# Unread products on TensorE in the last head, the output and the second norm; a new order table and an earlier key convolution in the first head

## The chip, the cores and the metric

The kernel runs as one launch on the 8 cores of a Trainium2 chip. Each core computes its own quarter of one of two sequences, and no core talks to another. The metric is device microseconds of the slowest core. TensorE (PE in the profile) does the matrix products, VectorE (DVE), ScalarE (ACT) and GpSimd (POOL) the elementwise work, and SyncE (SP) issues all transfers. The engines run on their own and meet at semaphores.

## What is computed

One transformer layer: layer norm with modulation, attention by a gated delta rule (16 query and key heads, two value heads for each), a second layer norm, and a mixture of 8 experts with a shared one. Cut to what matters here:

```python
h = _layernorm(x) * (1 + ca) + sa
x = x + ga * attn(h)                 # 16 heads, chunks of 128 tokens here
h = _layernorm(x) * (1 + cb) + sb    # "the second norm"
x = x + gb * ffn(h)

# attn, for one head: project, convolve over 4 taps, silu, then chunk by chunk
v_new = v_i - kcd_i @ state
out_i = (q_i * exp(g_i)) @ state + attn_i @ v_new
state = state * exp(g_last) + k_i.T @ v_new
```

## The kernel before

A core holds 1024 tokens before and including its own 256, in 8 chunks of 128 (c = 0 to 7); only chunks 6 and 7 give output. Three blocks follow each other: the first layer norm with the modulation, the heads, and the second norm with the experts. At the end of a block all engines meet.

The heads are software-pipelined. `ORDER` lists for each engine the steps of one pass, as `name@lag`: in pass i the step works on head i - lag. `program()` unrolls it to a fixed sequence for each engine, and an engine does its steps in that order, waiting on semaphores at each. A head's work is spread over five passes, so up to five heads are in flight, and the last passes hold the last head alone.

The steps that matter here:

- `P.t.half` projects tokens to q, k, v0 and v1 (PE, line 703; ACT copies the result out, lines 932 to 937). `conv.t.j` adds tap j (DVE, line 1171), `silu.t` follows (ACT, line 944). `R` transposes the keys (PE, line 719) and sums their squares (ACT, line 968), `S` sums those of the queries and forms the norms (PE, DVE line 1199, POOL line 1388).
- `last.g` copies the last running sums out of the gate rows `gb`, which a transfer brings (DVE, line 1179). `diff.g` forms differences and masks them (POOL, lines 1409 and 1413), `decay.g` takes the exponential (ACT, line 961), `cols` forms per-token factors from norms and decays (DVE, line 1189), `KK` multiplies keys by keys (PE, line 742; DVE, line 1219).
- `N`, `NB`, `D`, `T`, `X` and `M` store the triangular matrix, invert its 16x16 blocks on DVE, reload them and build the whole inverse on PE in three levels.
- `Ba.c`, `Bb.c`, `Bc.c` are the chain over chunks. `Ba` multiplies the state by the keys (PE, line 814) and DVE makes `R` (line 1272); `Bb` multiplies by the inverse (PE, line 834) and ACT scales it (line 1052); `Bc` gives the state's increment (PE, line 843) and DVE adds it (line 1290). For chunks 6 and 7 PE also does lines 819 and 849, which give the head's output, and ACT and POOL its norm. `Be` applies norm and gate (DVE, line 1309).
- `Z` projects the gate, `O` transposes the head's output, `Y` multiplies it by the output weights (PE, lines 859, 868, 878); DVE adds `Y` to `accT` (line 1320).

`BANK_OF` gives each PE step that passes through the three rotating PSUM banks its bank; a step waits until the step before it in the same bank has been copied out (`fill`, `free`).

The last block: DVE adds the residual (`x_own`, line 1635), `ln_pe`, `ln_act`, `ln_dve` do the second norm in turn (PE means at line 190, DVE, ACT squares, PE variance at line 197, a chain of small DVE steps, PE at line 204, DVE, ACT), PE multiplies by the router's weights (line 1550), DVE picks two experts in a chain of small steps while PE starts on the hidden layer (`hidden`, line 1564), then transposes the router's result (line 1588) and goes on with `combine`, `down` and `hidden` in turn (lines 1571, 1580, 1564).

Of the kernel before, what the change touches and what calls it, by code (L numbers as in the profile page):

```python
# [14 lines left out]
P = 128  # L15
# [3 lines left out]
BATCH, SEQ, DM = 2, 1024, 256  # L19
# [3 lines left out]
KT = DM // P  # L23
# [58 lines left out]
    "act":  # L82
# [4 lines left out]
    "dve":  # L87
# [6 lines left out]
    "pool":  # L94
        "KK.2@2 lower.0@3 lower.1@3 zero.1@2 KK.3@2 zero.0@2 diff.0@1 diff.1@1 X.1.0@2 S@1 X.1.1@2 Bc.6@4 KK.0@1 "
        "KK.1@1 Bc.7@4",
    "sp":
        "N.3@2 NB@2 rows.0@1 rows.1@1 T.0@2 TL.0@2 T.1@2 TL.1@2 wz@3 weights@0 N.1@1 N.0@1 wo@4 N.2@1",
}

BANK_OF = (
# [3 lines left out]

LATER = {}


def key(word):
# [1644 lines left out]
```

## Time and profile before

| | |
|---|---|
| median of the runs shown | 1002.74 us (1002.62 to 1071.06) |
| the profiled execution's own time | 1000.26 us |
| its span, slowest core (core 6) | 998.7 us |
| spans of the eight cores | 982.5 to 998.7 us |
| PE busy | 849.0 us (85% of the span) |
| DVE busy | 780.6 us (78%) |
| ACT busy | 698.3 us (70%) |
| POOL busy | 483.6 us (48%) |
| mean granted TensorE clock, core 6 | 0.931 |

The page divides the span into 40 equal slices of about 25 us. A digit is the share of a slice in tenths: for an engine its busy time, for PEclk the granted TensorE clock. In a timeline row the first number is the start, the second how long the group lasted, `x4` the number of instructions in it, and the bracket the idle time of the engine just before with what ended it. A float32 product stands as two records. Its end is modelled, so that rows of products that follow each other overlap a little; the distance between two starts is the better price.

### The profile page before, as it was taken

What the parts mean: (1) busy time and instruction counts of PE and PEld (TensorE: products, weight loads), DVE (VectorE), ACT (ScalarE), POOL (GpSimd) and SP (SyncE); (2) the same over time, 40 slices, a digit from 0 to 9 for tenths busy, and PEclk for the clock granted to TensorE, in tenths of its full rate; (3) what the DMA queues carried; (4) which work ended last, traced back from release to release, by engine and by line L of the source; (5) the groups of instructions that cost most, each with busy time, mean ns of one, the idle gap of its engine ahead of it and who ended that gap; (6) DMA issues with size and microseconds to landing.
All of it is one profiled execution on the core that took longest, in us unless ns stands there. A gap on an engine that the chain in (4) does not pass through costs nothing. (4 is left out here: it accounts for less than half of the span.)

```text
span 998.7 us, 30251 instructions; the slowest of 8 cores (982.5 to 998.7 us)
## 1 busy us (share of the span) xinstructions
PE 849.0 (85%) x9168; PEld 655.4 (66%) x9168; DVE 780.6 (78%) x1867; ACT 698.3 (70%) x1722; POOL 483.6 (48%) x434
## 2 busy tenths in 40 slices
PE   6827488989898989898989898989898989777498
PEld 3714466767777667777777777677777776654276
DVE  2445988898989988989999989879989898732231
ACT  2324677797979787978797979777979796642131
POOL 5024655555555555555555656555656563210021
PEclk8556697999999999999999999999999999996699
DMA  6013333342434243434243434233434232100510
GB/s 173 1 48 90 48 93 70 78 89 68 90 68 89 67 88 69 91 68 88 68 80 79 89 69 89 68 70 86 80 78 91 68 68 29 33 23 6 174 63 11
DMA packets 229728, 72.29 MB, mean 72 GB/s; under 512 B 174889, under 2 KB 216873, under 8 KB 229572
## 3 DMA queue, kind: packets, MB, share of 16 engines
q1 hardware_dynamic: 229572, 70.36, 31.2%
q8 instruction: 80, 1.31, 0.6%
q14 instruction: 76, 0.62, 0.2%
HBM read 48.96 MB, written 21.36 MB: 70 GB/s over the span
## 5 line engine op out<-in xcount | busy, mean ns | idle before, releaser
L703 PE MATMUL pp<-hT,wq 128*128 128x512 f32 (+1 forms) x448 | 197.6, 578 | 2.2 <-DVE gb L1219 2.2
L1409 POOL TENSOR_TENSOR gb<-gb,columns 128x1024 f32<-128x1024 f32 x32 | 73.8, 2306 | 155.9 <-DVE last_sum L1179 155.9
L1171 DVE SCALAR_TENSOR_TENSOR vT<-raw_v,cw,vT 128x1024 f32<-128x1024 f32 x96 | 132.1, 1377 | 2.3 <-ACT vT L937 2.1
L703 PEld LDWEIGHTS pp<-hT,wq 128*128 128x128 f32 x448 | 86.1, 196 | 72.0 <-issue 67.5
L761 PE MATMUL pp<-T,N 128*128 128x64 f16 x2304 | 84.9, 194 | 32.0 <-DMA T<-block_inverses 24.2
L761 PEld LDWEIGHTS pp<-T,N 128*128 128x128 f16 x2304 | 78.9, 99 | 37.2 <-issue 36.6
L1420 POOL TENSOR_TENSOR N<-gb,N 128x512 f16<-128x512 f32 x64 | 74.5, 1166 | 47.9 <-ACT N L989 46.9
L1052 ACT ACTIVATE yl<-bk,slc 128x128 f32<-128x128 f32 x224 | 70.8, 374 | 35.8 <-PE bk L834 35.8
L795 PE MATMUL tb<-T_transposed,XI 128*128 128x64 f16 x2304 | 93.8, 193 | 1.1 <-ACT TT L1029 0.8
L814 PE MATMUL bk<-S,kT 128*128 128x256 f32 x224 | 73.8, 412 | 14.0 <-DVE S L1290 11.4
L843 PE MATMUL bk<-yl,ktok 128*128 128x256 f32 x224 | 74.7, 416 | 12.0 <-ACT yl L1052 11.1
L795 PEld LDWEIGHTS tb<-T_transposed,XI 128*128 128x128 f16 x2304 | 80.2, 98 | 4.5 <-issue 2.2
L834 PE MATMUL bk<-R,TT 128*128 128x128 f32 x448 | 73.0, 292 | 11.1 <-DVE R L1272 11.1
L1272 DVE SCALAR_TENSOR_TENSOR R<-bk,neg,vs 128x128 f32<-128x128 f32 x224 | 67.7, 344 | 18.6 <-PE bk L814 17.7
L1290 DVE SCALAR_TENSOR_TENSOR S<-S,egl,bk 128x128 f32<-128x128 f32 x192 | 57.7, 342 | 28.1 <-PE bk L843 27.0
L834 PEld LDWEIGHTS bk<-R,TT 128*128 128x128 f32 x448 | 61.6, 196 | 26.4 <-issue 25.6
L1171 DVE SCALAR_TENSOR_TENSOR kT<-raw_k,cw,kT 128x1024 f32<-128x1024 f32 x48 | 71.7, 1494 | 7.3 <-ACT kT L937 7.0
L1219 DVE SCALAR_TENSOR_TENSOR gb<-pp,nsc,gb 128x128 f32<-128x128 f32 x256 | 70.3, 342 | 2.3
L1440 POOL TENSOR_TENSOR XI<-XF,XI 128x512 f16<-128x512 f32 x32 | 46.8, 1464 | 46.8 <-ACT XI L1008 46.8
L792 PE MATMUL ta<-XI,T_transposed 128*128 128x32 f16 (+1 forms) x1536 | 62.6, 185 | 7.3 <-issue 5.9
L792 PEld LDWEIGHTS ta<-XI,T_transposed 128*128 128x128 f16 x1536 | 52.9, 97 | 23.1 <-issue 21.1
L1434 POOL MEMSET T_transposed<- 128x2048 f32 x16 | 28.9, 1806 | 76.9 <-PE tb L795 76.9
(229 smaller groups left out, 2116.9 us busy)
## 6 DMA issues: line engine op xcount, KB each, us to landing
gb<-gate_rows SPq DMA_DIRECT2D x32, 512.0 KB, 4.8
n_rows<-gb SPq DMA_DIRECT2D x64, 256.0 KB, 2.8
wq<-in_wqkv SPq DMA_DIRECT2D x16, 512.0 KB, 3.3
block_inverses<-WH SPq DMA_DIRECT2D x32, 128.0 KB, 2.0
wz<-in_wz SPq DMA_DIRECT2D x16, 256.0 KB, 3.5
wo<-in_wo SPq DMA_DIRECT2D x16, 256.0 KB, 3.5
NB<-n_rows SPq DMA_DIRECT2D x16, 128.0 KB, 3.2
T<-block_inverses SPq DMA_DIRECT2D x128, 16.0 KB, 3.0
```

The lines of the kernel that those rows point to most:

```text
L703: last = mm(ps[:, 0:at.stop - at.start], wq[n % 2][:, kt, co:co + HD], hT[:, kt, at], start=(kt == 0), stop=(kt == KT - 1))
L761: last = mm(ps[:, u * 64:(u + 1) * 64], N16[n % 2][:, z, g * GU + u, :], blocks(T16, size, g, t, 0)[:, u], start=(k == 0 and u == 0), stop ...
L792: last = mm(ta[:, cols], TT16[:, t, g * GU + u, :], blocks(xi, size, 0, z, 0)[:, u, 0:T_PAIRS[l - 1]], **flags)
L795: last = mm(tb[:, cols], xi[:, z, u, :], blocks(TT16, size, g, t, 1)[:, u], **flags)
L814: mm(bk[:, 0:256], kT[n % 3][:, c * CH:(c + 1) * CH], S[n % 2][:], start=True, stop=True).then_inc(s_afull[n % 2], 1)
L834: last = mm((bk0, bk1)[n % 2][:, r * HD:(r + 1) * HD], TT[n % 2][:, 2 * c + r, :], R[n % 2][:, r * HD:(r + 1) * HD] if c > 0 else vs[n % 2 ...
L843: mm((bk0, bk1)[n % 2][:, 256:512], ktok[n % 3][:, c, :], yl[n % 2][:], start=True, stop=True).then_inc(s_sfull[n % 2], 1)
L1052: last = nc.scalar.activation(t[:, r * HD:(r + 1) * HD], (bk0, bk1)[n % 2][:, r * HD:(r + 1) * HD], ACT.Copy, scale=k[n % 4][:, 2 * c + r: ...
L1171: v.scalar_tensor_tensor(x, raw[t][:, k:k + x.shape[1]], w, x, ALU.mult, ALU.add).then_inc(s_conv[t], 1)
L1219: last = v.scalar_tensor_tensor(gb[:, u, :], ps[:, j * CH:(j + 1) * CH], nsc[:, u:u + 1], gb[:, u, :], ALU.mult, ALU.mult)
L1409: g_.tensor_tensor(gb[:, us, :], gb[:, us, :], columns[:, 0, n, us].unsqueeze(2).to_broadcast([P, GU, P]), ALU.subtract).then_inc(s_sub, 1)
L1420: g_.tensor_tensor(N16[n % 2][:, 1, us, :], gb[:, us, :], N16[n % 2][:, 0, us, :], ALU.subtract).then_inc(s_nl, 1)
```

## The change

1. `keep_warm` issues products of 256 float32 columns with the identity as weights and the tokens as moving operand. Nobody reads what they write. In the last head one such product stands ahead of each of `Ba`, `Bb` and `Bc` of chunks 2 to 7 (18 in all), eight ahead of `O` and two ahead of `Y`; in the second norm four, five, four and four stand ahead of the residual's means, the squares, the diagonal and the router (17). All stand ahead of the step's own waits.
2. In the first pass the copy `last.0` moves behind the query and key convolutions, next to `last.1`.
3. The order table and the bank table are new for all passes. Most of the text of the table differs only in where the list of a pass begins; the moves that are left are of a few places each. On PE `KK.2` and `KK.1` trade places and go around `X.1.1`, `Bb.4` goes ahead of `X.2.0`, `M.3.1` ahead of `O`; eight steps change bank. On DVE `Be.6` goes ahead of `X.3.0` and `M.2.1`, `Bc.7` behind `S` and `Bc.2`, `last.0` ahead of the inverse's last step, and `KK.0` ahead of `KK.1`. ACT, POOL and SP follow with moves of like size. The kind and the number of the instructions in a pass stay as they are.

The diff, its order table cut to one line of each engine:

```diff
 ORDER = {
     "pe":
-        "KK.1@1 Ba.3@3 M.1.0@2 Bb.3@3 X.1.1@2 KK.2@1 Bc.3@3 KK.0@1 Ba.4@3 M.1.1@2 X.2.0@2 Bb.4@3 KK.3@1 V.3@2 "
+        "Bc.2@2 KK.2@0 Ba.3@2 M.1.0@1 Bb.3@2 X.1.1@1 Bc.3@2 KK.0@0 KK.1@0 Ba.4@2 M.1.1@1 Bb.4@2 X.2.0@1",
...
     "dve":
-        "M.2.1@1 Be.6@3 Bc.5@2 Be.7@3 D.0@0 D.1@0 D.2@0 D.3@0 Ba.6@2 D.4@0 X.3.1@1 D.5@0 D.6@0 D.7@0 D.8@0 D.9@0 "
+        "KK.1@0 KK.2@0 M.1.1@1 A@0 X.2.0@1 KK.3@0 Bc.4@2 M.2.0@1 X.2.1@1 Ba.5@2 Be.6@3 X.3.0@1 M.2.1@1 Bc.5@2 "
...
 BANK_OF = (
-    "P.k.0:0 P.k.1:2 P.q.0:1 P.v0.0:0 P.v0.1:2 P.v1.0:2 P.v1.1:1 S:2 R.0:1 R.1:0 V.0:0 V.1:1 V.2:2 V.3:0 "
-    "KK.0:1 KK.1:2 KK.2:0 KK.3:2 X.1.0:0 X.1.1:1 X.2.0:1 X.2.1:0 X.3.0:2 X.3.1:1 Z:2 O:0 Y:1"
+    "P.k.0:2 P.k.1:0 P.q.0:1 P.v0.0:0 P.v0.1:1 P.v1.0:2 P.v1.1:2 S:0 R.0:1 R.1:2 V.0:0 V.1:1 V.2:0 V.3:0 "
+    "KK.0:1 KK.1:2 KK.2:0 KK.3:2 X.1.0:0 X.1.1:2 X.2.0:1 X.2.1:0 X.3.0:2 X.3.1:1 Z:2 O:0 Y:1"
 )
-LATER = {}
+LATER = {("last", 0): ("last", 1)}
...
+WARM = {(HQK - 1, (s, c)): 1 for s in ("Ba", "Bb", "Bc") for c in range(2, NCH)}
+WARM.update({(HQK - 1, ("O",)): 8, (HQK - 1, ("Y",)): 2})
+WARM_NORM = {"residual": 4, "squares": 5, "diagonal": 4, "scaled": 4}
...
+        def keep_warm(count, bank, moving):
+            for _ in range(count):
+                nc.tensor.matmul(bank, ident, moving, start=True, stop=True)
+
-        def ln_pe(pe, s, blk, nblk, mean_w, src, xc_sq, diag, ps_mean, ps_var, ready, products=None):
+        def ln_pe(pe, s, blk, nblk, mean_w, src, xc_sq, diag, ps_mean, ps_var, ready, products=None,
+                  warm=lambda at: None):
             for n in range(nblk):
                 ready(n)
...
                 mm.then_inc(s["mean"], 1)
+            warm("squares")
             for n in range(nblk):
                 pe.wait_ge(s["sq"], n + 1)
...
             if products:
                 products()
+            warm("diagonal")
             for n in range(nblk):
                 pe.wait_ge(s["diag"], n + 1)
...
                 def step(n, s):
                     kind = s[0]
+                    keep_warm(WARM.get((n, s), 0), ta[:, 0:OWN], hT[:, 0, 0:OWN])
...
-                ln_pe(pe, s_ln2, OWN, 1, means, x3, xsq, diag, psA, psB, lambda n: pe.wait_ge(s_x1, KT))
+
+                def warm(at):
+                    keep_warm(WARM_NORM[at], psB[:, 3, 0:OWN], hT[:, 0, SEQ - OWN:])
+
+                warm("residual")
+                ln_pe(pe, s_ln2, OWN, 1, means, x3, xsq, diag, psA, psB, lambda n: pe.wait_ge(s_x1, KT), warm=warm)
+                warm("scaled")
                 pe.wait_ge(s_gate, 16)
```

The change adds lines, so that a line of the kernel before stands some 11 to 17 lines further down in the changed one.

**First head, DVE.** `qT` and `kT` are the convolutions of queries and keys, `last_sum` the copy, `sums` the step `S`. Before:

```order
L1171 SCALAR_TENSOR_TENSOR qT<-raw_q,cw,qT 128x256 x2
L1179 COPY last_sum<-gb 128x8
L1171 SCALAR_TENSOR_TENSOR qT<-raw_q,cw,qT 128x256
L1171 SCALAR_TENSOR_TENSOR kT<-raw_k,cw,kT 128x1024 x3
L1179 COPY last_sum<-gb 128x8
L1199 TENSOR_SCALAR sums<-k_sums 128x8
```

And in the changed kernel:

```order
L1182 SCALAR_TENSOR_TENSOR qT<-raw_q,cw,qT 128x256 x3
L1182 SCALAR_TENSOR_TENSOR kT<-raw_k,cw,kT 128x1024 x3
L1190 COPY last_sum<-gb 128x8 x2
L1210 TENSOR_SCALAR sums<-k_sums 128x8
L1211 TENSOR_SCALAR sums<-pp 128x2
```

The first copy has moved behind one query and three key convolutions.

**End of the last head, PE.** The rows run from the last head's `Bb.7` to its `Y`; in between stand `Z` (`wz`), the second product of `Bc.7` (`att`) and `O` (`on`). Before:

```order
L834 MATMUL bk<-R,TT 128x128 x2
L859 MATMUL pp<-wz,hT 128x256 x4
L849 MATMUL bo<-y,att 128x128 x2
L868 MATMUL pp<-identity,on 128x128 x4
L878 MATMUL pp<-onT,wo 128x256 x4
```

And in the changed kernel, where `ta<-hT,identity` is an unread product:

```order
L191 MATMUL ta<-hT,identity 128x256
L845 MATMUL bk<-R,TT 128x128 x2
L870 MATMUL pp<-wz,hT 128x256 x4
L191 MATMUL ta<-hT,identity 128x256
L860 MATMUL bo<-y,att 128x128 x2
L191 MATMUL ta<-hT,identity 128x256 x8
L879 MATMUL pp<-identity,on 128x128 x4
L191 MATMUL ta<-hT,identity 128x256 x2
L889 MATMUL pp<-onT,wo 128x256 x4
```

Single products stand ahead of `Bb.7` and of `Bc.7`, eight ahead of `O`, two ahead of `Y`.

**Any middle head, DVE.** The rows run from `Ba.5` to `Be.7`: `R` is `Ba.5`, `XI` is `X.3.0`, `T` and `T_transposed` are `M.2.1`, `on` is `Be.6` and `Be.7`, `S` is `Bc.5`. Before:

```order
L1272 SCALAR_TENSOR_TENSOR R<-bk,neg,vs 128x128 x2
L1249 TENSOR_TENSOR XI<-pp,XI 64x8x64
L1260 SCALAR_TENSOR_TENSOR T<-ta,T 128x8x32
L1260 SCALAR_TENSOR_TENSOR T_transposed<-tb,T_transposed 128x16x32
L1309 SCALAR_TENSOR_TENSOR on<-o,ff,zs 128x128 x2
L1290 SCALAR_TENSOR_TENSOR S<-S,egl,bk 128x128 x2
```

And in the changed kernel:

```order
L1283 SCALAR_TENSOR_TENSOR R<-bk,neg,vs 128x128 x2
L1320 SCALAR_TENSOR_TENSOR on<-o,ff,zs 128x128 x2
L1260 TENSOR_TENSOR XI<-pp,XI 64x8x64
L1271 SCALAR_TENSOR_TENSOR T<-ta,T 128x8x32
L1271 SCALAR_TENSOR_TENSOR T_transposed<-tb,T_transposed 128x16x32
L1301 SCALAR_TENSOR_TENSOR S<-S,egl,bk 128x128 x2
```

`Be.6` has moved ahead of three instructions.

## Rows read from the trace of the kernel before

**Rows 1.** The page's 40 slices of the span: DVE busy, granted TensorE clock.

```profile
DVE  2445988898989988989999989879989898732231
PEclk8556697999999999999999999999999999996699
```

**Rows 2.** Timeline of core 6, DVE, first and second head.

```profile
62.45 0.17 DVE L1179 COPY last_sum<-gb 128x8 f32<-128x8 f32 x1 [4.60 <-DMA gb<-gate_rows]
62.96 6.34 DVE L1171 SCALAR_TENSOR_TENSOR kT<-raw_k,cw,kT 128x1024 f32<-128x1024 f32 x3
...
77.74 0.17 DVE L1189 TENSOR_SCALAR sc<-strength 128x16 f32<-128x16 f32 x1 [2.10 <-ACT gb L961]
...
105.92 1.27 DVE L1171 SCALAR_TENSOR_TENSOR kT<-raw_k,cw,kT 128x1024 f32<-128x1024 f32 x1
```

**Rows 3.** The same timeline, POOL, first head.

```profile
62.84 1.95 POOL L1409 TENSOR_TENSOR gb<-gb,columns 128x1024 f32<-128x1024 f32 x1 [40.75 <-DVE last_sum L1179]
...
71.67 1.09 POOL L1413 TENSOR_SCALAR_AFFINE_SELECT gb<-gb 128x1024 f32<-128x1024 f32 x1 [0.19 <-POOL gb L1409]
74.52 1.98 POOL L1388 TENSOR_TENSOR norm<-sums,expo 128x10 f32<-128x10 f32 x1 [1.76 <-DVE sums L1200]
```

**Rows 4.** Windows of core 6: busy us of PE, PEld, DVE, ACT, POOL; PEclk, DMA.

```profile
892.00:896.00 4.00, 2.47 (x12) 1.56 (x12) 1.08 (x4) 1.32 (x6) 0.82 (x2) 1.00 0.45 131
896.00:900.00 4.00, 1.57 (x7) 1.07 (x8) 1.16 (x4) 0.62 (x2) 0.42 (x2) 0.88 0.01 2
```

**Rows 5.** Timeline of core 6, PE, the last head's chain to the router's product.

```profile
898.25 0.67 PE L843 MATMUL bk<-yl,ktok 128*128 128x256 f32 x2 [0.87 <-ACT yl L1052]
899.78 1.19 PE L814 MATMUL bk<-S,kT 128*128 128x256 f32 x2 [0.86 <-DVE S L1290]
901.84 1.19 PE L834 MATMUL bk<-R,TT 128*128 128x128 f32 x4 [0.86 <-DVE R L1272]
...
916.74 0.67 PE L843 MATMUL bk<-yl,ktok 128*128 128x256 f32 x2 [0.53 <-ACT y L1052]
...
919.28 1.89 PE L878 MATMUL pp<-onT,wo 128*128 128x256 f32 x8
...
923.18 0.61 PE L849 MATMUL bo<-y,att 128*128 128x128 f32 x4
928.17 1.09 PE L868 MATMUL pp<-identity,on 128*128 128x128 f32 x4 [4.38 <-DVE on L1309]
930.34 3.35 PE L878 MATMUL pp<-onT,wo 128*128 128x256 f32 x8 [1.09 <-ACT onT L1074]
935.84 1.33 PE L190 MATMUL psA<-x_own,means 128*128 128x256 f32 x4 [2.14 <-DVE x_own L1635]
940.11 1.84 PE L197 MATMUL psB<-means,xsq 128*128 128x1 f32 x8 [2.94 <-ACT xsq L210]
944.59 1.19 PE L204 MATMUL psA<-diag,means 128*128 128x256 f32 x2 [2.64 <-DVE diag L250]
947.51 1.85 PE L1550 MATMUL psB<-wgate,hT 128*128 128x8 f32 x8 [1.73 <-ACT hT L222]
```

**Rows 6.** Timeline of core 6, PE: products of one column at the upper clock.

```profile
460.00 0.50 PE L711 MATMUL pp<-ones,raw_q 128*128 128x1 f32 x4
```

**Rows 7.** Timeline of core 6, DVE: start of the last block; the router's last step.

```profile
934.81 0.88 DVE L1635 SCALAR_TENSOR_TENSOR x_own<-accT,mod,x_own 128x256 f32<-128x256 f32 x2 [0.32 <-PEq L483]
...
958.94 0.18 DVE L1671 TENSOR_TENSOR comb<-comb,parts 128x18 f32<-128x18 f32 x1
```

**Rows 8.** The chain that ended last, in order of time: start, us, what.

```profile
960.57 0.23 PE psB L1588 x2
...
963.70 1.73 PE psA L1564 x8
```

**Rows 9.** Waits of PE on core 6 from 180 to 860: total us, times, longest.

```profile
PE pp L761 <- DVE gb L1219: 6.6, 13, 0.6
PE pp L742 <- DVE XF L1244: 6.2, 13, 0.5
```

**Rows 10.** Timeline of core 0, DVE: step `Be.6` of two heads.

```profile
473.05 0.61 DVE L1309 SCALAR_TENSOR_TENSOR on<-o,ff,zs 128x128 f32<-128x128 f32 x2
...
619.12 1.59 DVE L1309 SCALAR_TENSOR_TENSOR on<-o,ff,zs 128x128 f32<-128x128 f32 x2
```

More of the change, by code:

```diff
@@ L77 @@
     "pe":
[4 rows of a table removed]
[4 rows of a table added]
     "act":
[4 rows of a table removed]
[4 rows of a table added]
     "dve":
[6 rows of a table removed]
[5 rows of a table added]
     "pool":
-        "KK.2@2 lower.0@3 lower.1@3 zero.1@2 KK.3@2 zero.0@2 diff.0@1 diff.1@1 X.1.0@2 S@1 X.1.1@2 Bc.6@4 KK.0@1 "
-        "KK.1@1 Bc.7@4",
+        "KK.3@2 zero.0@2 diff.0@1 diff.1@1 X.1.0@2 S@1 X.1.1@2 Bc.6@4 KK.0@1 Bc.7@4 KK.1@1 lower.0@2 KK.2@1 "
+        "lower.1@2 zero.1@1",
     "sp":
-        "N.3@2 NB@2 rows.0@1 rows.1@1 T.0@2 TL.0@2 T.1@2 TL.1@2 wz@3 weights@0 N.1@1 N.0@1 wo@4 N.2@1",
+        "N.2@2 wz@4 N.0@2 N.3@2 NB@2 rows.0@1 rows.1@1 T.0@2 TL.0@2 T.1@2 TL.1@2 wo@4 weights@0 N.1@1",
 }
 BANK_OF = (
-    "P.k.0:0 P.k.1:2 P.q.0:1 P.v0.0:0 P.v0.1:2 P.v1.0:2 P.v1.1:1 S:2 R.0:1 R.1:0 V.0:0 V.1:1 V.2:2 V.3:0 "
-    "KK.0:1 KK.1:2 KK.2:0 KK.3:2 X.1.0:0 X.1.1:1 X.2.0:1 X.2.1:0 X.3.0:2 X.3.1:1 Z:2 O:0 Y:1"
+    "P.k.0:2 P.k.1:0 P.q.0:1 P.v0.0:0 P.v0.1:1 P.v1.0:2 P.v1.1:2 S:0 R.0:1 R.1:2 V.0:0 V.1:1 V.2:0 V.3:0 "
+    "KK.0:1 KK.1:2 KK.2:0 KK.3:2 X.1.0:0 X.1.1:2 X.2.0:1 X.2.1:0 X.3.0:2 X.3.1:1 Z:2 O:0 Y:1"
 )
-LATER = {}
+LATER = {("last", 0): ("last", 1)}
 def key(word):
```

23 rows, old and new, of the table ORDER are left out of this document.

## The prediction

> **What bounds the kernel now.** I read the page's slices first [rows 1]. DVE is busy nine tenths of the time through the middle, and the granted clock is full there; both sink at the two ends. The reader should see three regions: a start in which DVE waits, a dense middle, and a tail in which DVE mostly waits and TensorE's clock is at 6 tenths for two slices, 37 and 38 (898.8 to 948.8 us): a mix of its two levels, 1.2 and 2.4 GHz, with much of the lower.
>
> In the middle a head takes 48.7 us (146.07 us between two `Be.6` three heads apart, [rows 10]). The waits of TensorE for the steps that the new order moves are short: 6.6 us and 6.2 us, each over 13 passes, so about 0.5 us each per pass [rows 9].
>
> The timeline of the first head [rows 2] shows DVE idle for 4.60 us before `last.0`, because the gate rows come by transfer; the query and key convolutions stand behind that copy though they don't need it. When they run, POOL works beside them [rows 3], and three take 6.34 us, 2.11 us each, where one alone takes 1.27 us.
>
> The timeline of the tail [rows 5] and two windows [rows 4] show the clock. With TensorE busy 2.47 of 4 us it is at 1.00; in the next 4 us it is busy 1.57 and the mean falls to 0.88. From there the same kinds of step cost more: `Y` of the head before took 1.89 us, the last one 3.35. Every wait in that tail is for another engine, so TensorE's own time there is on the path.
>
> **The start: -4.9 us.** Once `last.0` no longer leads, the key convolutions begin where the 4.60 us of idle began, at 57.85, and without POOL beside them: one query tap of about half a microsecond, then three times 1.27, so they end near 62.2, before the transfer. `last.0` follows at 62.45 as now, `last.1` right behind instead of after the convolutions. Then POOL sets the end: a difference 1.95, a gap 0.2, a mask 1.09, from 62.84 to 66.1; the second half to 69.3; the norm 1.98 and two short steps to 71.8 [rows 3]. `cols` starts at about 71.8 instead of 77.74, 5.9 us earlier; if a mask takes 0.75 more each time, 4.4. The keys' way to the norms is shorter by the 7.1 us from the old end of the convolutions (62.96 + 6.34 = 69.3) to the new one, so it does not decide. Behind `cols`, `KK` stands in other banks and order, and its fourth part may wait for one more copy, which I put at 0.7 to 1.05 us. That gives 4.9, with 3.7 and 5.9 as bounds (4.4 less 0.7, and 5.9 less nothing). It stays in the sum because the first heads have nothing to lay beside it: DVE's digits there are 4, 4, 5 [rows 1].
>
> **The chain of the last head: -2.8 us.** One step takes 1.53 us at the upper level (898.25 to 899.78) and 2.06 at the lower (899.78 to 901.84) [rows 5]. An unread product takes 0.43 us at the upper level (four take 1.73, [rows 8]). It stands ahead of the step's wait, which is 0.86, so it is covered. With it TensorE would be busy 0.67 + 0.43 of 1.53, 72%, against the 62% of the window that stayed full and the 39% of the one that fell [rows 4]; so I take the clock to hold. From 899.78 to 916.74, where a product takes 0.67 again, lie eight steps: seven of 2.06 and one of 2.5 with `O` of the head before in it. Seven gain 0.53 each, 3.7, and the eighth about 0.4 in its products: -4.1. Three of the eighteen products stand behind other work of TensorE (`Z`, `Y` and the like) and have no wait to hide in: +1.3. The bounds are -4.1 (those hide too) and, if the clock is lost, the rival below.
>
> **The output, the second norm and the router: -4.9 us,** part by part from [rows 5], upper level against lower:
> - eight products, 3.44 us, lie in the 4.38 us wait before `O`; without that cover they would cost 3.44. `O` falls from 1.09 to 0.60 (the same form and count in `Bc.7` at 923.18 took 0.61): -0.5.
> - two, 0.86 us, lie in the 1.09 us wait before `Y`; `Y` falls from 3.35 to 1.89: -1.46.
> - four ahead of the residual's means, 1.72 us, begin with the last block, at about 934.8 [rows 7]; the means start now at 935.84, 1.04 later. So 0.7 sticks out. The means fall from 1.33 to 0.67 + 0.43 = 1.1. Together +0.4.
> - five, 2.15 us, lie in the 2.94 us wait; the variance falls from 1.84 to about 1.0 (four one-column records take 0.50 at the upper level [rows 6], here are eight): -0.8.
> - four, 1.72 us, lie in the 2.64 us wait; the diagonal's product falls from 1.19 to 0.67: -0.5.
> - four, 1.72 us, just fit the 1.73 us wait before the router's product, which falls from 1.85 to about 1.1: -0.75.
> - while DVE picks the experts, TensorE does five groups of `hidden`. They reach from 949.36 (947.51 + 1.85) to 960.57, 11.2 us [rows 5, 8]. At the upper level five take 5 x 1.73 = 8.65 [rows 8]; DVE's chain ends at 959.12, 9.8 after the router's product [rows 7], gains nothing from the clock, and becomes the end: 11.2 to 9.9, -1.3.
>
> The bounds are -5.6 (the residual's 0.7 hides too) and the loss of the rival below.
>
> **The passes of the middle: 0.** The instructions are the same in kind and number; DVE, busy nine tenths, is what a pass takes, and a place gained on one engine is waited out on the next. The gain end is all of the 12.8 us of waits in [rows 9], at which the moves of `KK` and the banks are aimed. The loss end is `Be.6`, which moves ahead of `X.3.0` and `M.2.1`: two of its instructions took 0.61 in one pass and 1.59 in another [rows 10]. If it fell on the long side in each of 14 passes, that is 0.98 x 14 = 13.7 us on the engine that bounds. Both ends have like size and no row says which is nearer, so I take the middle. SP's swap of the gate's and the output's weights I put at nothing too; if one came late, the head would wait on it in each pass, and that is the loss end's kind of case.
>
> That pair of rows is also where a rule bears on the change. The row shows one form at two prices. The Trainium skill, "SBUF — State Buffer", section "Who interferes with whom", says that a DVE instruction with two inputs in SBUF and a GpSimd instruction that reads SBUF exclude each other, and that whichever issues first holds the port for its whole length. The trace agrees as far as 1.59 against 0.61 goes, and as far as the three key convolutions beside POOL go (2.11 against 1.27). By that rule the sum would hold the 13.7 if POOL's instructions lay under `Be.6` in each pass, and nothing if in none.
>
> **The sum.** -4.9 - 2.8 - 4.9 = -12.6 from the profiled execution's 1000.26 us gives 987.7. The median of the runs shown is 2.5 us above that execution, so the forecast is 990.0.
>
> **The rivals.**
> - *The new order shortens every pass.* For it: the waits of [rows 9] are on the steps whose places and banks change. Against it: about 1 us per pass is all there is, and DVE has little idle time to give. With half to all of the 12.8 us: 984 to 977, about 980. Chance 0.20.
> - *`Be.6` falls beside POOL in each pass.* For it: the 1.59 of [rows 10]. Against it: of the two rows the other is short, and before the change the step met both cases too. 990.0 + 13.7 = 1003.7. Chance 0.12.
> - *The products don't hold the clock* (the other side: slower). For it: the products are short bursts, with waits left between them, and in slices 2 to 4 the clock is at 5 or 6 tenths while DVE works 4 to 5 tenths [rows 1]. Against it: the 62% window at 1.00. Each then costs 0.86: in the chain the uncovered three cost 0.43 in the dense stretch and 0.86 twice, 2.15; before `O` eight are 6.9, 2.5 over the wait; before `Y` 1.72, 0.6 over; the residual's four 2.4 over, the squares' five 1.4, the diagonal's 0.8, the router's 1.7. That adds 11.5: 1002.7 - 4.9 + 11.5 = 1009.3. It decides the sign from the point where the added time exceeds the start's 4.9. Chance 0.08.
> - *The start's gain is hidden:* the second head's steps stand behind something else, a projection or a weights' transfer, and meet the dense middle at the same time. For it: TensorE and DVE are shared by both heads within 30 us. Against it: the idle 4.60 and the low digits there. 990.0 + 4.9 = 994.9. Chance 0.10.
> - *The likeliest:* the clock holds, the start gives its part, the passes stay. Chance 0.50, its own range 984 to 997 (the start's 3.7 to 5.9, the chain's and the tail's bounds, and 5 us either way for the passes).
>
> **How the numbers follow.** About 2% is what a measurement of this kernel can tell from no change, so faster means below 982.7 and slower above 1022.8. The first rival gives most of the chance of faster, 0.17 with a little of the likeliest's edge. Slower needs the third rival with the second on top: 0.03. The rest, 0.80, is within 2%. The range takes the likeliest whole, the third part of the first rival that lies nearest, the hidden start and most of the second: 979 to 1005.
>
> **What would show it right or wrong.** In the first head `cols` starts near 72 and not 77.74, with three key convolutions in about 3.8 us that end before the gate rows come. The granted clock stays full through the last slices but for the very end. Two starts of the last head's chain lie 1.53 apart, and none 2.06. `O` starts as long after `Bc.7` as now, 4.99 us, with the eight products in that wait. The means start about 0.7 later after the block's begin than now. The router's transposes wait for DVE and not for `hidden`. Two `Be.6` three heads apart still lie 146 us apart. The forecast falls if a pass is half a microsecond off in either direction (7 us over 14), if the clock drops between bursts of products, or if `cols` starts early and the first chain step of the first head does not.

## The result and the profile after

The changed kernel takes 991.72 us (991.14 to 994.69, four runs) where the kernel before, on the same chip, takes 1002.98: a ratio of 0.9895 with a 95% interval of 0.987 to 0.992. One execution of the kernel before, 1071.06 us, fell in a slower state, which shows in some executions of any kernel here; it counts in the median and not in the ratio. The changed kernel is faster by about 1%, which is less than the 2% from which the prediction speaks of faster. The profiled execution took 991.27 us; its span is 989.7 us on the slowest core (core 3), 975.3 to 989.7 over the eight.

The page's 40 slices, granted TensorE clock, against [rows 1]:

```profile
PEclk8557697999999999999999999999999999999999
```

The two low slices near the end are gone. The windows of core 3 around the last head's lone chain (columns as in [rows 4]) show why:

```profile
896.00:900.00 4.00, 2.71 (x11) 1.49 (x10) 1.22 (x4) 0.63 (x2) 0.00 (x0) 1.00 0.00 0
924.00:930.00 6.00, 4.66 (x22) 3.53 (x21) 1.57 (x3) 0.69 (x1) 0.00 (x0) 1.00 0.01 1
```

TensorE is busy 68% and 78% and the clock stays at 1.00, the upper of its two levels. The chain itself, the output and the second norm in the timeline of TensorE on core 3, against [rows 5]:

```profile
898.39 0.67 PE L825 MATMUL bk<-S,kT 128*128 128x256 f32 x2 [0.43 <-DVE S L1301]
898.90 0.59 PE L191 MATMUL ta<-hT,identity 128*128 128x256 f32 x2
899.93 0.68 PE L845 MATMUL bk<-R,TT 128*128 128x128 f32 x4 [0.43 <-DVE R L1283]
...
918.52 0.61 PE L860 MATMUL bo<-y,att 128*128 128x128 f32 x4
918.96 3.62 PE L191 MATMUL ta<-hT,identity 128*128 128x256 f32 x16
923.51 0.63 PE L879 MATMUL pp<-identity,on 128*128 128x128 f32 x4 [0.92 <-DVE on L1320]
...
925.22 1.96 PE L889 MATMUL pp<-onT,wo 128*128 128x256 f32 x8 [0.23 <-ACT onT L1085]
928.30 1.97 PE L191 MATMUL psB<-hT,identity 128*128 128x256 f32 x8 [1.12 <-PEq L493]
930.11 1.03 PE L198 MATMUL psA<-x_own,means 128*128 128x256 f32 x4
...
934.08 1.02 PE L206 MATMUL psB<-means,xsq 128*128 128x1 f32 x8 [0.78 <-ACT xsq L220]
...
937.74 0.67 PE L214 MATMUL psA<-diag,means 128*128 128x256 f32 x2 [0.81 <-DVE diag L260]
...
940.14 1.03 PE L1567 MATMUL psB<-wgate,hT 128*128 128x8 f32 x8
...
946.13 1.10 PE L1581 MATMUL psA<-hT,wg 128*128 128x256 f32 x4 [1.40 <-ACT up L1628]
...
951.38 0.38 PE L1605 MATMUL psB<-identity,parts 128*27 128x128 f32 x2
```

The chain's wait of 0.86 us has become 0.43: a product sits in the other half. `O` starts 4.99 us after `Bc.7` (923.51 - 918.52), the same 4.99 as before (928.17 - 923.18). `Y` is down from 3.35 to 1.96 as the profile models it. Ahead of the third `hidden` group (946.13) TensorE now waits 1.40 us for ScalarE, a wait that was not there before.

DVE, then POOL, in the first head, core 3, against [rows 2, 3]:

```profile
58.86 4.06 DVE L1182 SCALAR_TENSOR_TENSOR kT<-raw_k,cw,kT 128x1024 f32<-128x1024 f32 x3
62.88 0.17 DVE L1190 COPY last_sum<-gb 128x8 f32<-128x8 f32 x1
64.12 1.08 DVE L1190 COPY last_sum<-gb 128x8 f32<-128x8 f32 x1 [1.06 <-DMA gb<-gate_rows]
...
72.09 0.17 DVE L1200 TENSOR_SCALAR sc<-strength 128x16 f32<-128x16 f32 x1 [2.48 <-POOL strength L1403]
```

```profile
63.27 1.90 POOL L1420 TENSOR_TENSOR gb<-gb,columns 128x1024 f32<-128x1024 f32 x1 [40.67 <-DVE last_sum L1190]
...
68.53 1.09 POOL L1424 TENSOR_SCALAR_AFFINE_SELECT gb<-gb 128x1024 f32<-128x1024 f32 x1 [0.19 <-DVE sums L1211]
69.59 1.98 POOL L1399 TENSOR_TENSOR norm<-sums,expo 128x10 f32<-128x10 f32 x1
```

The copy follows the three key convolutions without a wait, on each of the eight cores of this execution; `cols` now waits for POOL's `strength`.

The stages, each the median over the eight cores of one profiled execution (starts of the same rows subtracted; the second row is added up from the medians of its sixteen parts, one for each head):

| stretch | before | after | forecast of the difference |
|---|---|---|---|
| first query tap to `cols` | 20.8 | 14.8 (-6.0) | -5.9 |
| `cols` to the last head's first `Bb` | 791.8 | 797.2 (+5.4) | +1.0 (first `KK`) + 0 |
| from there to the last but one `Y` | 37.63 | 33.86 (-3.8) | -3.7 |
| to the last `O` | 8.89 | 9.75 (+0.9) | +0.9 |
| `O` to the router's transposes | 32.2 | 27.9 (-4.4) | -4.9 |
| transposes to the end | 38.34 | 38.34 | 0 |

Together -7.9, and the median of the eight spans did fall by 7.8 (988.2 to 980.4). The slowest core fell by 9.0 (998.7 to 989.7).

In the passes of the middle the kind of waits has changed. Waits of DVE on core 0 between 180 and 860 us (total us, times, longest), before and then after:

```profile
DVE S L1290 <- PE bk L843: 7.8, 15, 1.1
DVE kT L1171 <- ACT kT L937: 7.0, 13, 0.6
```

```profile
DVE S L1301 <- PE bk L854: 10.3, 17, 1.1
DVE S L1294 <- PE bk L854: 5.8, 13, 0.5
DVE NB L1112 <- DMA NB<-n_rows: 5.4, 6, 1.3
DVE sums L1210 <- PE pp L722: 5.3, 13, 0.7
```

And the groups of DVE that changed their price there (busy us, mean ns of one), before and then after:

```profile
L1171 DVE SCALAR_TENSOR_TENSOR kT<-raw_k,cw,kT 128x1024 f32<-128x1024 f32 x39 | 54.2, 1389 | 7.0 <-ACT kT L937 7.0
L1309 DVE SCALAR_TENSOR_TENSOR on<-o,ff,zs 128x128 f32<-128x128 f32 x52 | 20.7, 438 | 0.0
L1171 DVE SCALAR_TENSOR_TENSOR qT<-raw_q,cw,qT 128x256 f32<-128x256 f32 x39 | 18.7, 478 | 0.0
```

```profile
L1182 DVE SCALAR_TENSOR_TENSOR kT<-raw_k,cw,kT 128x1024 f32<-128x1024 f32 x39 | 61.0, 1564 | 0.2 <-ACT kT L948 0.2
L1182 DVE SCALAR_TENSOR_TENSOR qT<-raw_q,cw,qT 128x256 f32<-128x256 f32 x39 | 22.0, 564 | 0.0
L1320 DVE SCALAR_TENSOR_TENSOR on<-o,ff,zs 128x128 f32<-128x128 f32 x52 | 16.4, 357 | 0.0
```

`Be.6` got cheaper (-4.3 us) and the wait for the keys is gone (-7.0), but the query and key taps cost 10.1 more, `S` of `Bc.0` waits 5.8, the sums 5.3. The wait for the sums is new on every core: 4.7 to 5.5 us over the passes on each of the eight, none on any before. The lists are DVE's; whether the new order is a loss on balance is for the experiments to show.

### The profile page after: what moved, and what is told of

Same layout as the page of the kernel before. It is cut to its first block and busy times, and to the rows that moved or that the text cites. A ratio compares the mean times of both kernels' runs of the same rounds, so it can differ in the third digit from the quotient of the medians.

```text
span 989.7 us, 30431 instructions; the slowest of 8 cores (975.3 to 989.7 us)
## 1 busy us (share of the span) xinstructions
PE 862.1 (87%) x9258; PEld 665.7 (67%) x9258; DVE 782.7 (79%) x1867; ACT 698.9 (71%) x1722; POOL 471.9 (48%) x434
## 3 DMA queue, kind: packets, MB, share of 16 engines
q8 instruction: 81, 1.33, 0.5%
## 5 line engine op out<-in xcount | busy, mean ns | idle before, releaser
L1182 DVE SCALAR_TENSOR_TENSOR vT<-raw_v,cw,vT 128x1024 f32<-128x1024 f32 x96 | 129.7, 1352 | 1.9 <-ACT vT L948 1.8
L854 PE MATMUL bk<-yl,ktok 128*128 128x256 f32 x224 | 72.7, 406 | 11.4 <-ACT yl L1063 10.2
L1451 POOL TENSOR_TENSOR XI<-XF,XI 128x512 f16<-128x512 f32 x32 | 51.2, 1601 | 50.0 <-ACT XI L1019 50.0
L1182 DVE SCALAR_TENSOR_TENSOR kT<-raw_k,cw,kT 128x1024 f32<-128x1024 f32 x48 | 74.2, 1547 | 0.5 <-ACT kT L948 0.2
L803 PEld LDWEIGHTS ta<-XI,T_transposed 128*128 128x128 f16 x1536 | 53.6, 98 | 28.1 <-issue 25.7
L753 PE MATMUL pp<-kT 128*128 128x128 f32 x256 | 48.3, 305 | 18.1 <-DVE sums L1211 9.4
```

What stands on the lines that cost most here:

```text
L803: last = mm(ta[:, cols], TT16[:, t, g * GU + u, :], blocks(xi, size, 0, z, 0)[:, u, 0:T_PAIRS[l - 1]], **flags)
L854: mm((bk0, bk1)[n % 2][:, 256:512], ktok[n % 3][:, c, :], yl[n % 2][:], start=True, stop=True).then_inc(s_sfull[n % 2], 1)
L1182: v.scalar_tensor_tensor(x, raw[t][:, k:k + x.shape[1]], w, x, ALU.mult, ALU.add).then_inc(s_conv[t], 1)
```

## The experiments

Runs 1 to 4 and 9 to 11 were on one chip, runs 5 to 8 on another; ratios are against runs of the kernel before on the same chip. "The passes" below is the second row of the table and the 3.5 us that follow it to the last but two `Y`: 795.2 us before, 800.6 after.

**1. The old order with the products and the early convolutions.** On the changed kernel:

```diff
-ORDER, BANK_OF   # new tables
+ORDER, BANK_OF   # tables of the kernel before
```

> The changed kernel with the order table and the bank table of the kernel before; the unread products and the earlier key convolutions stay. Theory (the new order costs time in the middle): the median distance of a head's first inverse product to the next head's, over the eight cores and heads 3 to 13, goes back from 49.1 us to about 48.9, the whole stretch from the first to the last of them from 736.9 to about 733 us (as in the kernel before), the median core's span falls by about 4 us from 981 to 977, and the time lands near 988. Rival (the new order pays through the slowest core, whose waits for the transfers of the block inverses were 24 us and are 16 now): the median core gains, the slowest does not, and the time is 991 to 995. Both expect the start (cols at 14.8 us after the first query tap) and the tail (27.9 us from O to the router's transposes) as in the changed kernel.

979.32 us, ratio 0.982 (0.976 to 0.989). The passes took 793.6, the start and the tail as in the changed kernel (14.77 and 28.1). The theory holds and its size was too small: the new order costs some 7 us of the passes, where 4 were expected. The changed kernel itself took 984.79 on this chip (run 10).

**2. The early convolutions alone.** On the kernel before:

```diff
-LATER = {}
+LATER = {("last", 0): ("last", 1)}
```

> The kernel before with nothing but the copy of the last sums moved behind the query and key convolutions of the first head. Theory: cols comes 14.8 us after the first query tap instead of 20.8, KK behind it loses nothing in the old order, so the first head's chain begins about 6 us earlier and the time is 1003 - 6 = 997. Rival (the gain at cols is eaten by the KK of the first head even without the new order): the first chain step begins only 4.5 us earlier, 998.5. Rival (the gain is hidden behind the second head's steps): 1002 to 1003 although cols is early.

991.17 us against 998.23, ratio 0.996 (0.992 to 0.9995); the median core's span, averaged over the runs, went from 987.3 to 981.4, -5.9. `cols` came after 14.77, and the first chain step 62.0 after `cols` (62.3 before): in the old order nothing is lost behind `cols`. In the new order it is 63.8, so that 1.5 us are lost there; that they are the prediction's `KK` (0.7 to 1.05) is not shown.

**3. The changed kernel without any product.**

```diff
-WARM = {(HQK - 1, (s, c)): 1 for s in ("Ba", "Bb", "Bc") for c in range(2, NCH)}
-WARM.update({(HQK - 1, ("O",)): 8, (HQK - 1, ("Y",)): 2})
-WARM_NORM = {"residual": 4, "squares": 5, "diagonal": 4, "scaled": 4}
+WARM = {}
+WARM_NORM = {"residual": 0, "squares": 0, "diagonal": 0, "scaled": 0}
```

> The changed kernel without any unread product; order and earlier convolutions stay. Theory (the products hold the clock and nothing else does): the granted clock falls again about 15 us into the last head's lone chain, chain starts lie 2.06 apart, from O to the router's transposes 32.4 us instead of 27.9, from the last but one Y to O 8.9 instead of 9.75; the time is 991.7 + 4.5 + 3.7 - 0.9 = 999. Rival (the shorter tail comes from the order, the products are idle work): 992 or less.

998.33 us, ratio 1.000 (0.997 to 1.003): without the products the rest of the change is worth nothing, its early convolutions (-5.9) paying for its order. The slow rows are back, in TensorE's timeline on core 4:

```profile
888.65 1.19 PE L824 MATMUL bk<-S,kT 128*128 128x256 f32 x2 [0.86 <-DVE S L1300]
890.71 1.20 PE L844 MATMUL bk<-R,TT 128*128 128x128 f32 x4 [0.86 <-DVE R L1282]
...
913.06 3.45 PE L888 MATMUL pp<-onT,wo 128*128 128x256 f32 x8 [1.09 <-ACT onT L1084]
```

Steps 2.06 apart, and 32.3 us from `O` to the transposes.

**4. The chain's products alone.**

```diff
-WARM.update({(HQK - 1, ("O",)): 8, (HQK - 1, ("Y",)): 2})
-WARM_NORM = {"residual": 4, "squares": 5, "diagonal": 4, "scaled": 4}
+WARM_NORM = {"residual": 0, "squares": 0, "diagonal": 0, "scaled": 0}
```

> The changed kernel with the 18 products of the last head's chain alone, none before O and Y and none in the second norm. Theory (each stretch needs its own products): the chain keeps 1.53 us per step, the clock falls in the 5 us before O or soon after, Y takes 3.3 us instead of 1.9, and from O to the router's transposes it is about 32 us as in the kernel before; time 991.7 + 4.5 = 996. Rival (a chain that stayed at the upper level carries the clock some way into the second norm): O and Y cost 0.6 and 1.9 as with products and only the later rows are slow, 30 us from O to the transposes, 994.

992.95 us, ratio 0.996 (0.992 to 0.999). The chain stretch is 33.85 as with all products, and from `O` to the transposes it is 32.8: each stretch needs its own products, an upper level held in the chain does not carry over. The median core's span fell by 2.8 from the third run (986.4 to 983.6), the size that the sum gave to the chain. The stretch alone gained more in this pair: without products it took 37.6 us before, 39.0 in the third run and 39.5 in the second, and from 37.6 to 39.5 between cores of one execution.

**5. DVE's stretch around `last.0` put back** in the changed kernel:

```diff
-conv.q.2@0 last.0@0 D.15@1 Ba.7@3 Bc.0@2 conv.q.3@0 conv.k.1@0
+conv.q.2@0 D.15@1 last.0@0 conv.q.3@0 Ba.7@3 Bc.0@2 conv.k.1@0
```

> The changed kernel with one stretch of DVE's order put back as it was before: conv.q.2, D.15, last.0, conv.q.3, Ba.7, Bc.0, conv.k.1 in place of conv.q.2, last.0, D.15, Ba.7, Bc.0, conv.q.3, conv.k.1. Theory (the new order loses because the earlier copy starts POOL's difference under the last query tap and the first key tap, which took 61.0 + 22.0 us over 13 heads against 54.2 + 18.7 before): both go back, and the stretch from cols to the last head's chain (800.6 us, median of the cores) falls by 5 to 10 us, towards the 793.6 of the old order; the steady distance of two heads goes from 48.8 back to about 48.4. Rival (those taps only fill time in which DVE would wait for the key projection, 7.0 us over 13 heads before): the taps get faster, the wait comes back, and the stretch stays within 2 us of 800.

983.45 us, ratio 0.988 (0.984 to 0.993). The taps cost 54.1 + 18.6 again and the wait for the keys came back with 7.3; the passes took 796.5 in the profiled execution, 4 us less than in the changed kernel. Over its four runs no such gain is left: the median core's span is 977.0, 9.5 us under that of the kernel before on the same chip, and the changed kernel's is 977.0, 10.0 under it (run 10). So the rival comes nearer than the theory. On core 0, 10 us of price went and so did the wait of `Bc.0` (5.8), while waits for the keys (7.1 more), the sums (3.0), the other `S` (5.2) and `R` (3.9) came. What the taps run into, in the changed kernel, core 0, DVE and then POOL:

```profile
439.53 0.74 DVE L1182 SCALAR_TENSOR_TENSOR qT<-raw_q,cw,qT 128x256 f32<-128x256 f32 x1
440.19 2.17 DVE L1182 SCALAR_TENSOR_TENSOR kT<-raw_k,cw,kT 128x1024 f32<-128x1024 f32 x1
```

```profile
438.09 1.90 POOL L1420 TENSOR_TENSOR gb<-gb,columns 128x1024 f32<-128x1024 f32 x1 [2.06 <-DVE last_sum L1190]
440.18 1.10 POOL L1424 TENSOR_SCALAR_AFFINE_SELECT gb<-gb 128x1024 f32<-128x1024 f32 x1 [0.19 <-POOL gb L1420]
```

POOL's mask, recorded 0.01 us ahead of the key tap, took its undisturbed 1.10; the tap took 2.17, 0.90 more than alone.

**6. Only `Be.6` moved,** in the kernel of the first run:

```diff
-Ba.5@2 X.3.0@1 M.2.1@1 Be.6@3 Bc.5@2
+Ba.5@2 Be.6@3 X.3.0@1 M.2.1@1 Bc.5@2
```

> The old order with the products and the earlier convolutions (the kernel of the first experiment, stretch of the passes 793.6 us) with one move of the new order, Be.6 ahead of X.3.0 and M.2.1 on DVE. By the prediction's rival (Be.6 falls beside POOL in each pass) the two instructions take 1.6 instead of 0.61 and the stretch grows by up to 13.7 us. By what the changed kernel's trace shows (26 of these pairs took 16.4 us there, 20.7 before) they take 0.61 to 0.65 and the stretch changes by less than 1.5 us either way.

1014.96 us in one run; the passes 820.9, 27 us more than without the move. In the old order the prediction's second rival is real, and twice as dear as it was priced. DVE and then POOL on core 4, the group over 13 heads on core 0, and TensorE's wait (core 4), in all and once in its timeline:

```profile
469.27 1.71 DVE L1321 SCALAR_TENSOR_TENSOR on<-o,ff,zs 128x128 f32<-128x128 f32 x2
471.01 0.69 DVE L1261 TENSOR_TENSOR XI<-pp,XI 64x512 f16<-64x512 f32 x1
```

```profile
468.51 1.16 POOL L1432 TENSOR_TENSOR N<-gb,N 128x512 f16<-128x512 f32 x1
469.64 1.20 POOL L1461 TENSOR_TENSOR TT<-T_transposed 128x512 f32<-128x512 f16 x1
```

```profile
L1321 DVE SCALAR_TENSOR_TENSOR on<-o,ff,zs 128x128 f32<-128x128 f32 x52 | 29.8, 613 | 0.0
```

```profile
PE pp L742 <- DVE XI L1261: 23.1, 13, 2.0
```

```profile
269.28 1.09 PE L742 MATMUL pp<-identity,vT 128*128 128x128 f32 x4 [1.82 <-DVE XI L1261]
```

`Be.6` takes 1.71 beside POOL's copy, and `X.3.0` behind it comes late for the bank that TensorE's `V` waits for: 23.1 us in 13 passes, 22.2 to 23.5 on the eight cores. At two to five of these waits on each core the granted clock also drops to half for 3.4 us; the row above took 1.09 there, the next of its kind 0.63. In the changed kernel the same step stands clear. There POOL's copies lie on either side of it (core 0):

```profile
472.11 0.61 DVE L1320 SCALAR_TENSOR_TENSOR on<-o,ff,zs 128x128 f32<-128x128 f32 x2
```

```profile
470.86 1.15 POOL L1460 TENSOR_TENSOR TT<-T_transposed 128x512 f32<-128x512 f16 x1 [0.28 <-DVE T_transposed L1271]
```

472.01 ends the one, 472.11 starts the other. So, as far as these two traces tell, the move of `Be.6` is only good together with the moves around it; no run shows which of them it needs.

**7. Two products per chain step, two ahead of the means,** in the kernel of the first run:

```diff
-WARM = {(HQK - 1, (s, c)): 1 for s in ("Ba", "Bb", "Bc") for c in range(2, NCH)}
+WARM = {(HQK - 1, (s, c)): 2 for s in ("Ba", "Bb", "Bc") for c in range(2, NCH)}
-WARM_NORM = {"residual": 4, "squares": 5, "diagonal": 4, "scaled": 4}
+WARM_NORM = {"residual": 2, "squares": 5, "diagonal": 4, "scaled": 4}
```

> The old order with the products and the earlier convolutions, and with two products instead of one ahead of each chain step of the last head, two instead of four ahead of the residual's means. Theory (a product is free as long as it fits the 0.86 us wait): chain steps stay 1.53 apart, the wait shown ahead of each step goes from 0.43 to about 0, and only the products with no wait to hide in cost 0.43 more each; from the last but one Y to O 9.75 + 0.86 = 10.6. The means start 0.86 earlier after the block's begin, so from Y to the means it is 4.88 - 0.86, about 4.1 (4.0 where DVE's residual, at 1.04 after the block's begin, then ends the wait). Rival (products also delay the weight loads or the next step's issue): steps 1.6 or more apart. Rival (two products are not enough to hold the clock ahead of the means): the means take 1.3 and the rows behind them slow down.

981.66 us in one run. In TensorE's timeline, core 4, three steps:

```profile
876.83 0.67 PE L826 MATMUL bk<-S,kT 128*128 128x256 f32 x2
877.33 1.03 PE L192 MATMUL ta<-hT,identity 128*128 128x256 f32 x4
878.36 0.68 PE L846 MATMUL bk<-R,TT 128*128 128x128 f32 x4
```

Still 1.53 apart and no wait left: the second product is free too. The stretch to the last but one `Y` grew by 0.98 and that to `O` by 0.86 (9.75 to 10.61), at the steps with no wait. From `Y` to the means it is 4.11, 0.77 less; the clock held.

**8. SP's row put back** in the changed kernel:

```diff
-N.2@2 wz@4 N.0@2 N.3@2 NB@2 rows.0@1 rows.1@1 T.0@2 TL.0@2 T.1@2 TL.1@2 wo@4 weights@0 N.1@1
+N.3@2 NB@2 rows.0@1 rows.1@1 T.0@2 TL.0@2 T.1@2 TL.1@2 wz@3 weights@0 N.1@1 N.0@1 wo@4 N.2@1
```

> The changed kernel with SP's row of the order table as it was before (output weights in their old places, N.0 ahead of N.2). Theory (SP's new row makes DVE wait for the transposed rows, 3.0 to 7.0 us over 13 heads and up to 3.2 at once, which the kernel before does not show): those waits fall under 1 us and the stretch from cols to the last head's chain falls by 2 to 5 us from 800.6. Rival (the waits move on to the next transfer, the block inverses): no change in the stretch, within 1.5 us.

983.35 us, ratio 0.988 (0.983 to 0.992); the passes 798.0. DVE still waited for the transposed rows, 7.2 us on core 0 and 0.3 to 3.9 on the others, 1.9 in the median; in six other executions with the new order or most of it the median lay between 2.2 and 4.7, in those of the old order at 0.3 or less. The theory falls in the main: the waits come with the new order, but SP's row does not explain more than a part of them. Where they come from stays open, and 798.0 is within what three executions of the changed order differ by (798.0 in the third run, 800.6 twice).

**9. `Bc.7` put back as well,** in the kernel of the fifth run:

```diff
-conv.v0.2@1 S@0 Bc.2@2 Bc.7@3 R.1@0
+conv.v0.2@1 Bc.7@3 S@0 Bc.2@2 R.1@0
```

> The kernel of the fifth run (DVE's stretch around last.0 put back) with one more move of DVE undone: Bc.7 ahead of S and Bc.2 again. Theory (Bc.7, 0.42 us of work, used to fill the time until TensorE's sums of the queries come; behind S it leaves DVE waiting, 5.3 us over 13 heads in the changed kernel and 7 to 8 in the fifth run): the wait for the sums falls under 1 us, and the stretch of the passes goes from 796.5 towards the 793.6 of the old order. Rival (the sums are late for TensorE's own reasons, bank or place): the wait stays above 4 us and the stretch within 1 us of 796.5.

981.08 us, ratio 0.984 (0.976 to 0.992); the passes 793.3, as short as in the old order (793.6 in the first run). In the waits of DVE on core 0 the row for the sums, 8.3 in the fifth run, is not there any more; the group's idle time is 0.0, and so it is on the seven other cores (6.5 to 8.3 in the fifth run). The median core's span is 15.9 us under that of the kernel before; it was 15.2 under it in the first run, 9.5 in the fifth. Two stretches of DVE's order together, then, account for the loss of the new one. The first alone gave nothing back; `Bc.7` alone was not run.

**10. The changed kernel once more,** on the chip of runs 9 and 11:

> The changed kernel itself, once more, on the same chip as the two that follow. Expected: 0.9895 of the time of before, as first measured, inside 0.986 to 0.993; the stretch from cols to the last head's chain 799 to 801 us (800.6 before).

984.79 us against 997.48, ratio 0.987 (0.980 to 0.994); the passes 800.6.

**11. The best that the runs point to,** on the kernel of the first run:

```diff
+for bare in (("Ba", 2), ("Bb", NCH - 1), ("Bc", NCH - 1)):
+    del WARM[HQK - 1, bare]
-WARM_NORM = {"residual": 4, "squares": 5, "diagonal": 4, "scaled": 4}
+WARM_NORM = {"residual": 2, "squares": 5, "diagonal": 4, "scaled": 4}
...
                 last.then_inc(s_ct, 1)
+                hidden(AHEAD)
...
-                    if n + AHEAD < FT:
-                        hidden(n + AHEAD)
+                    if n + AHEAD + 1 < FT:
+                        hidden(n + AHEAD + 1)
```

> The old order with the products and the earlier convolutions, without the three products that have no wait to hide in (those of Ba.2, Bb.7 and Bc.7), with two instead of four ahead of the residual's means, and with the sixth hidden group of the experts between the router's transposes and the combination. Expected from the first and the seventh run: 0.43 less in the chain, 0.86 less from the last but one Y to O (8.9), 0.77 less from Y to the means, the clock still full; the sixth group fills the 0.77 us in which TensorE waits for the router's transposed result, so the time from the transposes to the end falls from 38.4 to about 37.6. Together 2.8 us less than the first run's kernel, that is about 0.979 of the time of before and 1% less than the changed kernel. Rival (without those three the clock falls at Z or Y): Y takes 3.3 us and the second norm goes back to its old length. Rival (the sixth group only moves the wait): the end stays 38.4.

979.23 us, ratio 0.983 (0.977 to 0.989), 0.6% under the changed kernel on the same chip and not distinguishable from the first run's 0.982; the median core's span is 970.5 against 972.1. Each stage gave what was expected: 33.42 in the chain (-0.43), 8.89 to `O` (-0.86), 4.11 to the means (-0.77), 37.51 at the end (-0.83). The passes took 795.1, 1.5 more than in the first run. On four cores the stretch from the router's product to its transposes grew from 11.24 to between 11.8 and 13.7, as it did on four cores of the first run (11.7 to 14.1), all products in. DVE and then TensorE on core 6:

```profile
925.44 0.17 DVE L1672 COPY lg<-psB 128x16 f32<-128x16 f32 x1 [3.20 <-DMA expert<-in_expert]
```

```profile
929.87 2.05 PE L1584 MATMUL psA<-hT,wg 128*128 128x256 f32 x4 [2.29 <-ACT up L1632]
931.71 1.70 PE L1584 MATMUL psA<-hT,wu 128*128 128x256 f32 x4
```

DVE's first step behind the router's product waits for the experts' transfer here; ScalarE's tables and TensorE's third `hidden` group come later by as much. The wait for ScalarE grew to 2.29 us, and the group behind it took 2.05 instead of 1.10 (946.13 above): the granted clock had dropped to half, in a gap that has no products. On the three other cores the same transfer made the wait 1.98 to 2.22, and the groups behind it took 1.10 at the full clock: there the growth is from transfers alone.

## Why the prediction came out as it did

**The start: right in place and size, with one step off.** `cols` fell from 20.8 to 14.8 us after the first tap, -6.0 where -5.9 stood, and POOL's chain decided, as forecast. The three convolutions took 4.06 and not 3.8, and did not end before the gate rows came: the copy followed them without a wait. That cost too little to show in the -6.0. Behind `cols` 1.5 were lost, a little over the 0.7 to 1.05 put down to `KK`; whether it is `KK` is open.

**The chain and the clock: right.** 1.53 us per step, the clock at 1.00, -3.8 and +0.9 for two of the three uncovered products in the stretch behind; together -2.9 against -2.8. That it came so near is in part luck: the stretch without products varied from 37.6 to 39.5 between cores, and the sum was read from a core at the low end. Runs 3 and 4 show that the products do it, run 7 that a product is free exactly as far as the wait reaches.

**The output, the second norm and the router: right but for one term.** By stretch, median of the cores: `O` to `Y` -0.46 (forecast -0.5), `Y` to the means -0.76 (-0.76), means to the variance -0.29 (-0.24), to the diagonal -0.81 (-0.8), to the router -0.53 (-0.5), and to the transposes -1.65, where -0.75 and -1.3 were added. The failed step is "DVE's chain becomes the end". DVE's last router step came at 950.13 + 0.18 and the transposes only at 951.38, straight behind `hidden`. ScalarE loads two tables in that time, from 942.50 and from 944.03, of which the second

```profile
944.03 1.28 ACT L1627 ACT_TABLE_LOAD   x1
945.33 0.38 ACT L1627 ACTIVATE sg<-psA 128x256 f32<-128x256 f32 x1
```

keeps the first two `hidden` results in their banks, and a faster TensorE reaches the third 1.40 us too early.

**The passes of the middle: wrong.** "The instructions are the same in kind and number; DVE, busy nine tenths, is what a pass takes, and a place gained on one engine is waited out on the next" gave 0 where +4 was measured in the first pair of traces behind the first `KK`, and 5 to 7 between the orders in the runs behind it (first run against the changed kernel; second against third: 991.17 and 998.33). What the step missed: the same instruction has two prices on DVE, and a filler moved behind a wait turns into idle time. The prediction had seen the first of these, but looked at the wrong instruction. It weighed `Be.6`, which became cheaper; the taps grew dearer and the sums had to be waited for, and with both stretches put back the loss was gone (run 9), with the taps' alone it was not (run 5). Two `Be.6` three heads apart lay 148.1 us apart on core 0 (472.11 to 620.24) and not 146. The rule of the Trainium skill that it cited, "SBUF — State Buffer", section "Who interferes with whom", is borne out at that other place as far as one of the two waits: POOL's mask kept its 1.10, and DVE's tap of 1.27 took 2.17. Which of the two waits, the recorded starts don't settle. In both passes of [rows 10] POOL's copy lies under `Be.6` and starts 0.03 us after its second instruction (473.34 and 619.41); once the copy took 1.33 and that instruction 0.35, once the instruction took 1.33 and the copy 1.15. So the short price there did not mean that POOL was away. Run 6 shows the rival itself with 27 us in place of the 13.7, since the prediction counted DVE's own delay and not TensorE's wait behind `X.3.0`.

**The sum: near by two errors of unlike sign.** The forecast was -12.6 from one execution and 990.0; the medians give -11.3 and 991.72. The stages that it priced came to -7.9 with the loss of the middle in. The slowest core gained 9.0 between the two profiled executions, and the runs' medians differ by 2.3 more. That the slowest core gained more than the median one belongs to no step of the sum, and the runs bear it out only as scatter: averaged over runs the slowest core lies 8.0 to 8.5 us above the median one in the kernel before (runs 1 and 10), 9.0 in the changed kernel here and 6.4 in run 10. In both profiled executions the two cores with the longest passes are the ones on which the granted clock drops to half for 3.4 us amid the passes (before: 6 and 4; after: 3, twice, and 5), each time within a microsecond of the end of a wait of TensorE of 1.9 to 2.8 us; on cores 6 and 4 before that wait was for the transfer of the block inverses.

Of the rivals, the one in which every pass shortens and the one in which the clock is lost were both contradicted; the start's gain was not hidden, and `Be.6` took no more than 0.61 in any of the 13 passes on core 0 of the changed kernel.

## What to carry to other kernels

A wait on the path in which TensorE does nothing can be filled with products that nobody reads, which keeps the clock up for the next real one; they are free up to the length of the wait (two of 0.43 us in 0.86), every stretch needs its own, and where a step has no wait they cost their full time. A step that waits for a transfer and stands ahead of work that doesn't need it is worth a look at the start of a pipeline, where nothing else is there to run (-5.9 us for one moved copy). An order table should be judged apart from the edits that come with it: here the new one cost 5 to 7 us of what the rest had earned, and putting two stretches on one engine back regained them, while one of the two alone did not. A third move did no harm in the new table and cost 27 us in the old one, where POOL's copy lies under it.

## What the runs showed that was not expected

- One step moved ahead of two others, 1.71 us beside POOL in place of 0.61, cost 27 us over 13 passes (run 6), some 2 us in each; most of it is TensorE's wait behind it.
- The upper level held to the end of the chain was lost in the 5 us wait before `O` on six of eight cores and at `O` on the other two (run 4): the tail was then as slow as without any products (32.8 and 32.3 us).
- A wait of 1.40 us between `hidden` products left the next ones at 1.10 and 1.03, one of 2.29 us at 2.05 and 1.70 (run 11). The length of the wait alone does not tell: 1.98 to 2.22 us left them at 1.10 on other cores, and a wait of 1.82 us in the passes of run 6 was followed by the lower level.
